# Another order of the stages of four batches in the software-pipelined loop of a two-block Flamingo layer

## The chip, the cores and the metric

The kernel runs on one core of a Trainium2 chip. The metric is device time in microseconds (us): the median of several runs. The core has five engines that run their own instruction streams and meet only at semaphores: TensorE (PE in the rows, PEld for its weight loads), VectorE (DVE), ScalarE (ACT), GpSimd (POOL) and SyncE (SP), which here only issues DMAs. A wait written on an engine holds everything that stands behind it in that engine's stream.

## The reference

Two blocks over x of 32 batches x 256 tokens x 256 features, with a context of 77 rows per batch:

```python
x = x + tanh(g_xattn[0]) * xattn0(layernorm(x), ctx)   # q, k, v projections, relu scores, relu output
x = x + tanh(g_ffn[0])   * ffn0(layernorm(x))          # 256 -> 1024 -> 1024 -> 256, weights +1 or -1
x = x + tanh(g_xattn[1]) * xattn1(layernorm(x), ctx)   # argmax over ctx picks memory rows, then 16-head softmax
x = x + tanh(g_ffn[1])   * ffn1(layernorm(x))          # shared gated MLP + top 8 of 64 experts, capacity 128
```

The experts see the tokens of all batches, in order, and each takes its first 128.

## The kernel before, in words

The work is cut by batch. Each batch goes through four stages: A is the first attention, B the first feed-forward net, C the second attention, D the router, the shared MLP and the table of rows for the experts. An expert phase follows that reads this table, one expert after another, and adds into the output with indirect DMAs.

The stages of four batches run side by side. Each engine has a function `body(n)` that issues its part of A for one batch, B for another, C for a third, D for a fourth; `m, c, d, e` stand for batches n+1, n-1, n-2, n-3. `body` is run in a hardware loop (`Fori(4, NB - 1)`), and written out at both ends, where `on(...)` leaves out what doesn't exist. The order of the calls inside `body` is the order of the engine's stream, written by hand; no planner moves anything. The steps named below (with their lines on the engine that matters):

- A: `a_kv`, `a_vals`, `a_q`, `a_s`, `a_sv` on PE and ACT, `a_l` and `a_x1` on DVE, then layer norm 1 (`ln_sums`, `ln_moments`, `ln_coef` on POOL at L766, `ln_shift` on DVE, `ln_norm` on ACT). Its normed rows are split into a high and a low f16 part (`high`, `low`) and turned by a DMA transpose (`turn(1)`, L463).
- B: `b_l0` (L1288), `b_l1` (L1306), `b_l2` (L1322) on PE. ACT makes the high part, DVE the low part (L1798) of each. The accumulators are `bank[0]` and `bank[1]`, shared with `d_gu`. `b_x2` on DVE (L1812) makes x2, then layer norm 2, which is turned on PE by `across(2)` (L1224).
- C: `c_qp`, `c_am` (scores for the argmax), `c_argmax` on DVE (L1825 to L1836, it writes `hot`), `c_cnt` on PE (L1350, it reads `hot`), `c_counts` and `c_values` on DVE, `c_vb` on PE (L1377). Then eight groups of logits `c_lg(0..7)` on PE (L1370); DVE takes the maxima `c_max`, ACT the exponentials `c_exp` and the high part `c_phi`, DVE the low part `c_plo`. `turn_p(0..3)` (L474) transposes the probabilities by DMA, `c_av(0..3)` (L1393) uses them, `c_norm` on DVE divides. `across(4)` turns the result, `c_wc` projects it, `c_x3` makes x3, and layer norm 3 follows.
- D: `d_route`, `d_gu(0..3)`, `d_cp`, `d_dn` on PE; `d_max`, `d_gu`, `d_choose`, `d_ac`, `d_pos`, `d_slots`, `d_x4` on DVE. `d_slots` (L1939 to L1951) writes the table slots; SP's `pass_rows` (L485) copies the rows into `xs`; POOL's `scatter('a'..'p')` (L722) writes 16 indirect DMAs per batch. The last batch has `scatter_last` (the same line) and then 64 `add_out` (L859), one per expert.

At the end SP also loads the experts' weights between the last bodies: `load_held` (L575) four times after each of `body(NB - 2)`, `body(NB - 1)`, `body(NB)` and `body(NB + 1)`, and three more (L572) after `body(NB - 1)`. All of SP's DMAs stand in one queue.

## Time and profile before

| | before |
|---|---|
| median of 3 runs | 1708.49 us (1707.98 to 1712.31) |
| the profiled execution | 1710.62 us, its span 1708.9 us |
| PE, PEld busy | 90%, 77% |
| DVE, ACT, POOL busy | 77%, 60%, 59% |

The span has three parts. Up to about 209 us the pipeline fills; from there to about 1330 us it turns over one batch per period; then it drains, and from about 1500 us the experts run. Each number of a row is from one profiled execution. In the rows a duration of PE includes its pipeline; the step from one start to the next is what PE spends.

### The profile page before, as it was taken

What the parts mean: (1) busy time and instruction counts of PE and PEld (TensorE: products, weight loads), DVE (VectorE), ACT (ScalarE), POOL (GpSimd) and SP (SyncE); (2) the same over time, 40 slices, a digit from 0 to 9 for tenths busy, and PEclk for the clock granted to TensorE, in tenths of its full rate; (3) what the DMA queues carried; (4) which work ended last, traced back from release to release, by engine and by line L of the source; (5) the groups of instructions that cost most, each with busy time, mean ns of one, the idle gap of its engine ahead of it and who ended that gap; (6) DMA issues with size and microseconds to landing.
All of it is one profiled execution on the core that took longest, in us unless ns stands there. A gap on an engine that the chain in (4) does not pass through costs nothing.

```text
span 1708.9 us, 50224 instructions
## 1 busy us (share of the span) xinstructions
PE 1533.9 (90%) x15780; PEld 1308.4 (77%) x15780; DVE 1312.4 (77%) x4611; ACT 1018.1 (60%) x2789; POOL 1006.8 (59%) x1517
## 2 busy tenths in 40 slices
PE   2879999999999999999999999999999986478885
PEld 1768888888888888888888888888888865367774
DVE  5468888888888888888888888888888865456564
ACT  2456666666666666666666666666666653334443
POOL 3114566666666666666666666666666644365554
PEclk8989999999999999999999999999999997799998
DMA  7624444444433333433333333333333334558886
GB/s 224 190 55 101 101 102 100 93 98 99 87 74 79 84 82 83 92 77 77 80 84 80 84 77 77 77 80 81 80 81 77 91 67 111 126 139 207 201 196 129
DMA packets 382151, 176.21 MB, mean 103 GB/s; under 512 B 310175, under 2 KB 371561, under 8 KB 382104
## 3 DMA queue, kind: packets, MB, share of 16 engines
q1 hardware_dynamic: 348312, 156.45, 38.8%
q0 software_dynamic: 33792, 19.17, 6.6%
q8 instruction: 24, 0.39, 0.1%
q14 instruction: 23, 0.19, 0.0%
HBM read 51.63 MB, written 111.84 MB: 96 GB/s over the span
## 4 chain that ended last, share of the span: by engine, by line
PE 62%; DMA 14%; issue 8%; DVE 7%; ACT 4%; POOL 3%; SPq 1%; POOLq 0%; DVEq 0%; ACTq 0%
PE bank L1306 24%; PE bank L1200 9%; DMA out<-h_h,aid 9%; PE ps_yo L1200 7%; PE ps_yo L1322 3%; PE bank L1288 3%; DMA pt<-p_hl 3%; PE ps_m L1200 2%; PE ps_pt L1200 2%; PE ps_lg L1370 2%; PE ps_pt L1272 2%; ACT p L977 2%; POOL table L722 2%; PE ps_pt L1265 1%; PE ps_tr L1200 1%
## 5 line engine op out<-in xcount | busy, mean ns | idle before, releaser
L722 POOL DMA_INDIRECT table<-xs,slot x496 | 511.7, 1032 | 189.5 <-issue 158.3
L769 POOL TENSOR_TENSOR rs<-nt,minushalf 128x2 f32<-128x2 f32 x128 | 95.6, 747 | 311.4 <-DVE nt L1756 310.9
L977 ACT ACTIVATE p<-ps_lg,rmax 128x77 f32<-128x77 f32 x1024 | 248.6, 335 | 50.9 <-DVE rmax L1868 49.4
L1306 PE MATMUL bank<-h_h,held 128*128 128x256 f16 x2048 | 266.2, 273 | 1.4 <-DVE h_l L1798 1.1
L1306 PE MATMUL bank<-h_l,held 128*128 128x256 f16 x2048 | 265.7, 273 | 0.0
L1306 PEld LDWEIGHTS bank<-h_l,held 128*128 128x128 f16 x2048 | 200.6, 98 | 23.4
L1306 PEld LDWEIGHTS bank<-h_h,held 128*128 128x128 f16 x2048 | 195.4, 98 | 27.6 <-issue 1.6
L1798 DVE SCALAR_TENSOR_TENSOR h_l<-bank,h_h 128x512 f16<-128x512 f32 x256 | 172.7, 684 | 33.3 <-ACT h_h L954 23.8
L949 ACT ACTIVATE h_h<-bank 128x512 f16<-128x512 f32 x128 | 76.4, 597 | 156.1 <-PE bank L1288 156.1
L1200 PE MATMUL bank<-xt,gu_h 128*128 128x256 f16 x1024 | 157.1, 277 | 3.1 <-DVE ac L1964 2.9
L1288 PE MATMUL bank<-xt,held 128*128 128x256 f16 x1024 | 134.1, 282 | 22.8 <-DMA xt<-rows_hl 13.4
L1868 DVE TENSOR_REDUCE rmax<-ps_lg 128x4 f32<-128x308 f32 x256 | 120.6, 476 | 43.8 <-PE ps_lg L1370 43.4
L859 POOL DMA_INDIRECT out<-h_h,aid x64 | 98.7, 1543 | 85.9 <-DVE aid L2183 72.3
L1288 PEld LDWEIGHTS bank<-xt,held 128*128 128x128 f16 x1024 | 98.1, 101 | 39.5 <-DMA xt<-rows_hl 14.4
L1200 PEld LDWEIGHTS bank<-xt,gu_h 128*128 128x128 f16 x1024 | 94.3, 99 | 29.8 <-DVE ac L1964 16.4
L1322 PE MATMUL ps_yo<-held,h_h 128*128 128x256 f16 x512 | 114.3, 272 | 0.6 <-DVE h_l L1798 0.6
L1322 PE MATMUL ps_yo<-held,h_l 128*128 128x256 f16 x512 | 114.3, 270 | 0.0
L1873 DVE TENSOR_TENSOR p_hl<-p,p_hl 128x640 f16<-128x640 f32 x128 | 105.8, 827 | 0.6 <-ACT p_hl L984 0.3
L893 ACT ACTIVATE xn<-x,nb,rs 128x256 f32<-128x256 f32 x128 | 69.9, 593 | 59.6 <-DVE nb L1761 59.6
L1742 DVE BATCH_NORM_STATS2 stats<-x 128x6 f32<-128x256 f32 x256 | 95.3, 414 | 12.9 <-DMA x<-in_x 9.5
L954 ACT ACTIVATE h_h<-bank 128x512 f16<-128x512 f32 x128 | 77.3, 604 | 41.9 <-PE bank L1306 41.2
L1200 PE MATMUL bank<-xt,gu_l 128*128 128x256 f16 x512 | 99.2, 276 | 0.0
(271 smaller groups left out, 3884.8 us busy)
## 6 DMA issues: line engine op xcount, KB each, us to landing
ew<-in_e_wts SPq DMA_DIRECT2D x48, 384.0 KB, 3.9
table<-xg SPq DMA_DIRECT2D x8, 1284.0 KB, 14.8
xg<-table SPq DMA_DIRECT2D x64, 160.5 KB, 3.4
xs<-xr SPq DMA_DIRECT2D x31, 320.0 KB, 2.8
x<-in_x SPq DMA_DIRECT2D x32, 256.0 KB, 2.8
out<-x SPq DMA_DIRECT2D x32, 256.0 KB
table<-xs,slot POOLq DMA_INDIRECT x496
held<-in_e_wts SPq DMA_DIRECT2D x16, 384.0 KB, 5.0
```

The source lines that it names most:

```text
L722: return g.indirect_dma_start(out=table, out_offset=bass.IndirectOffsetOnAxis(ap=slots[:, t, k:k + 1], axis=0), in_=rows[:, t, :], in_offs ...
L769: g.tensor_tensor(rs[i][:, :], nt[i][:, 0, :], minushalf[:, :], ALU.pow).then_inc(ln_root[i], 1)
L859: g.indirect_dma_start(out=out, out_offset=bass.IndirectOffsetOnAxis(ap=aid[u][:, 0:1], axis=0), in_=ey[u][:, :], in_offset=None, bounds_c ...
L977: ins = a.activation(p32[r % 2][:, h * S2:(h + 1) * S2], ps_lg[:, g_, h % HB * S2:(h % HB + 1) * S2], ACT.Exp, bias=rmax[r % 2][:, h:h + 1])
L1200: ins = mm(out_, s_, m_, start=(start and i == 0), stop=(stop and i == len(seq) - 1))
L1288: ins = mm(four(bank[j % 2])[:, m % 2], s_, m_, start=(k == 0), stop=(k == 3))
L1306: ins = mm(two(bank[j % 2])[:, m % 2, :], wb1[:, k, m * P:(m + 1) * P], hp[:, k, :], start=(i == 0 and k == 0), stop=(i == 1 and k == FK - 1))
L1322: ins = mm(two(ps_yo)[:, t, :], hp[:, k, t * P:(t + 1) * P], wb2[:, k, :], start=(i == 0 and k == 0), stop=(i == 1 and k == FK - 1))
L1742: last = v.bn_stats(stats[i][:, t, :], src[:, t, :])
L1798: v.scalar_tensor_tensor(hl[:, 2 * j:2 * j + 2, :], two(bank[j % 2]), 0.0, hh[:, 2 * j:2 * j + 2, :], ALU.max, ALU.subtract).then_inc(lo.s ...
L1868: v.tensor_reduce(rmax[r % 2][:, g_ * HB:(g_ + 1) * HB], ps_lg[:, g_, 0:HB * S2].rearrange("p (h k) -> p h k", k=S2), AX, ALU.max, negate= ...
L1873: v.tensor_tensor(p_hl[r % 2][:, 1, :], p32[r % 2][:, :], p_hl[r % 2][:, 0, :], ALU.subtract).then_inc(p_lo.sem, 1)
```

## The change

Nothing is computed differently and nothing is added: every call stands in its stream once per batch as before, at another place. The bodies of DVE, ACT and POOL also begin at another point of the cycle, which moves calls between the loop and the code written out ahead of it and behind it (those ahead are left out below). DVE's tail for the last batch, written out before, is now `body(NB + 2)` with what `body(NB + 1)` holds for it. PE's and SP's code behind the loop is unchanged.

```diff
@@ -527,13 +527,13 @@
                              xg[1][:, :].unsqueeze(1).to_broadcast([P, len(es), TW])).then_inc(table_dma, 16)
 
             def body(n):
-                p, m, c, d, e = n + 2, n + 1, n - 1, n - 2, n - 3
-                if on(e):
-                    pass_rows(e)
+                m, c, d, e = n + 1, n - 1, n - 2, n - 3
                 if on(m) and not early(m):
                     load_x(m)
-                if on(d):
-                    turn_p(2, d)
+                if on(e):
+                    store_x4(e)
+                if on(m) and not early(m):
+                    load_ctx(m)
                 if on(n) and past(n):
                     turn(1, n)
                 if on(d):
@@ -544,13 +544,13 @@
                     turn(3, d)
                 if on(m) and not early(m):
                     turn_x(m)
-                if on(p) and not early(p):
-                    load_ctx(p)
-                if on(e):
-                    store_x4(e)
                 if on(c):
                     turn_p(0, c)
+                if on(d):
+                    pass_rows(d)
+                if on(c):
                     turn_p(1, c)
+                    turn_p(2, c)
 
             sp.wait_ge(bools_ok, 1)
             load_split(9)
@@ -796,36 +796,25 @@
             def body(n):
                 m, c, d, e = n + 1, n - 1, n - 2, n - 3
                 if on(n):
-                    ln_coef(1, n)
-                if on(c):
-                    stack_keys(c)
-                if on(d):
-                    keep_x2(d)
-                if on(e):
-                    scatter('a', e)
-                    scatter('b', e)
-                    scatter('c', e)
-                    scatter('d', e)
-                    scatter('e', e)
-                if on(c):
-                    ln_coef(2, c)
-                if on(n):
                     keep_x1(n)
                 if on(e):
-                    scatter('f', e)
                     scatter('g', e)
-                    scatter('h', e)
                 if on(m):
                     ln_coef(0, m)
+                if on(e):
+                    scatter('h', e)
                 if on(d):
                     ln_coef(3, d)
+                if on(m):
+                    ln_norm(m)
                 if on(n):
                     take_ctx(n)
                 if on(m):
                     split_ctx(m)
-                    ln_norm(m)
                 if on(n):
                     take_keys(n)
+                if on(c):
+                    keep_x2(c)
...
@@ -835,6 +824,18 @@
...
                     scatter('p', e)
+                if on(m):
+                    ln_coef(1, m)
+                if on(d):
+                    scatter('a', d)
+                    scatter('b', d)
+                    scatter('c', d)
+                    scatter('d', d)
+                    scatter('e', d)
+                    scatter('f', d)
+                if on(n):
+                    ln_coef(2, n)
+                    stack_keys(n)
@@ -1013,43 +1014,22 @@
             def body(n):
...
                 m, c, d, e = n + 1, n - 1, n - 2, n - 3
                 if on(d):
-                    c_exp(2, d)
-                if on(n):
-                    a_q(n)
-                if on(d):
-                    c_exp(3, d)
+                    c_exp(4, d)
                 if on(e):
-                    d_ac(0, e)
-                if on(d):
-                    c_phi(1, d)
-                if on(e):
-                    d_ac(1, e)
-                if on(n):
-                    a_s(n)
-                if on(e):
-                    d_gu(2, e)
-                if on(d):
-                    c_exp(4, d)
-                if on(n):
-                    a_sv(n)
-                if on(e):
-                    d_gu(3, e)
+                    d_ac(3, e)
                 if on(d):
                     c_exp(5, d)
-                if on(e):
-                    d_ac(2, e)
-                    d_ac(3, e)
-                if on(d):
                     c_phi(2, d)
+                if on(c):
+                    b_l1(2, c)
+                if on(n):
+                    ln_norm(1, n, x1, xn[1])
+                if on(d):
                     c_exp(6, d)
-                if on(c):
-                    b_l1(2, c)
-                if on(n):
-                    ln_norm(1, n, x1, xn[1])
+                if on(n):
+                    high(1, n, xn[1][:, :, :])
                 if on(d):
                     c_exp(7, d)
-                if on(n):
-                    high(1, n, xn[1][:, :, :])
                 if on(c):
                     b_l1(3, c)
@@ -1074,40 +1054,56 @@
...
-                if on(c):
-                    c_stack(c)
                 if on(n):
                     b_l1(0, n)
                 if isinstance(n, int) and n == 0:
                     split_high(FOR_C)
                 if on(c):
+                    c_stack(c)
                     c_vb(c)
+                if on(n):
+                    b_l1(1, n)
+                if on(c):
                     c_exp(0, c)
-                if on(n):
-                    b_l1(1, n)
-                if on(c):
-                    c_exp(1, c)
                 if on(n) and early(m):
                     tr_high(m)
                 if on(m):
                     a_vals(m)
+                    a_kv(m)
+                if on(c):
+                    c_exp(1, c)
                 if on(d):
                     d_gu(0, d)
+                    d_route(d)
+                    d_gu(1, d)
+                if on(c):
+                    c_exp(2, c)
+                if on(m):
+                    a_q(m)
+                if on(d):
+                    d_ac(0, d)
                 if on(c):
                     c_phi(0, c)
                 if on(m):
-                    a_kv(m)
-                if on(d):
-                    d_route(d)
-                    d_gu(1, d)
+                    a_s(m)
+                if on(d):
+                    d_ac(1, d)
+                    d_gu(2, d)
+                if on(c):
+                    c_exp(3, c)
+                if on(d):
+                    d_gu(3, d)
+                if on(m):
+                    a_sv(m)
+                if on(c):
+                    c_phi(1, c)
+                if on(d):
+                    d_ac(2, d)
@@ -1459,44 +1461,44 @@
...
             def body(n):
                 m, c, d, e = n + 1, n - 1, n - 2, n - 3
-                if on(d):
-                    c_lg(2, d)
                 if on(e):
                     d_gu(0, e)
                 if on(d):
-                    c_lg(3, d)
+                    c_lg(2, d)
                 if on(e):
                     d_route(e)
                     d_gu(1, e)
+                if on(d):
+                    c_lg(3, d)
                 if on(n):
                     a_q(n)
                 if on(e):
                     d_gu(2, e)
+                if on(n):
+                    a_s(n)
+                if on(d):
+                    c_lg(4, d)
+                if on(e):
                     d_cp(e)
-                if on(d):
-                    c_lg(4, d)
-                if on(n):
-                    a_s(n)
+                    d_gu(3, e)
+                if on(n):
+                    a_sv(n)
+                if on(d):
+                    c_lg(5, d)
+                if on(c):
+                    b_l1(4, c)
+                    b_l1(5, c)
+                if on(d):
+                    c_lg(6, d)
+                if on(c):
+                    b_l1(6, c)
+                if on(d):
+                    c_lg(7, d)
                 if on(e):
-                    d_gu(3, e)
-                if on(d):
-                    c_lg(5, d)
-                if on(n):
-                    a_sv(n)
-                if on(c):
-                    b_l1(4, c)
-                if on(d):
-                    c_lg(6, d)
-                if on(c):
-                    b_l1(5, c)
-                    b_l1(6, c)
+                    d_dn(0, e)
                 if on(d):
                     c_av(0, d)
                 if on(e):
-                    d_dn(0, e)
-                if on(d):
-                    c_lg(7, d)
-                if on(e):
                     d_dn(1, e)
                 if on(c):
@@ -1530,14 +1532,14 @@
...
                 if on(n):
                     b_l1(1, n)
+                if on(c):
+                    c_cnt(c)
+                if on(n):
                     b_l1(2, n)
-                if on(c):
-                    c_cnt(c)
-                if on(n):
                     b_l1(3, n)
                 if on(c):
+                    c_vb(c)
                     c_lg(0, c)
-                    c_vb(c)
                     c_lg(1, c)
@@ -1979,79 +1981,12 @@
...
-                    c_plo(0, d)
-                if on(e):
-                    d_gu(1, e)
-                    d_ac(0, e)
-                    d_pos(e)
-                if on(d):
...
-                if on(e):
-                    d_slots(e)
-                if on(d):
-                    c_max(7, d)
+                if on(d):
                     c_norm(0, d)
-                if on(c):
-                    b_l1(2, c)
                 if on(e):
                     d_x4(e)
+                if on(c):
+                    b_l1(2, c)
@@ -2066,31 +2001,97 @@
                     c_norm(1, d)
                 if on(c):
                     b_x2(c)
+                    ln_sums(2, c, x2, x2_ok)
                 if on(d):
                     c_norm(2, d)
                 if on(c):
-                    ln_sums(2, c, x2, x2_ok)
                     ln_moments(2, c)
                 if on(n):
                     b_l0(0, n)
+                if on(d):
+                    c_norm(3, d)
                 if on(c):
                     ln_shift(2, c)
-                if on(d):
-                    c_norm(3, d)
                 if on(n):
                     b_l0(1, n)
                 if on(d):
                     low(4, d, att[:, :, :])
+                if on(n):
+                    b_l0(2, n)
                 if on(c):
                     low(2, c, xn[2][:, :, :])
                 if on(n):
-                    b_l0(2, n)
                     b_l0(3, n)
                 if on(d):
                     c_x3(d)
                     ln_sums(3, d, x3, x3_ok)
+                    ln_moments(3, d)
                 if on(c):
                     c_qp(c)
+                if on(d):
+                    ln_shift(3, d)
+                if on(c):
+                    c_argmax(c)
+                    c_counts(c)
+                if on(d):
+                    low(3, d, xr[:, :, 0:D])
+                if on(c):
+                    c_values(c)
+                    c_max(0, c)
+                if on(n):
...
+                if on(c):
+                    c_max(1, c)
+                if on(n) and early(m):
+                    tr_low(m)
+                if on(m):
+                    a_v(m)
+                if on(n):
+                    b_l1(1, n)
+                if on(c):
+                    c_max(2, c)
+                if on(d):
+                    d_max(d)
+                    d_gu(0, d)
+                    d_gu(1, d)
+                    d_choose(d)
+                if on(c):
+                    c_max(3, c)
+                    c_plo(0, c)
+                if on(d):
+                    d_ac(0, d)
+                if on(m):
+                    a_l(m)
+                if on(d):
+                    d_ac(1, d)
+                    d_gu(2, d)
+                    d_gu(3, d)
+                if on(m):
+                    a_x1(m)
+                if on(c):
+                    c_max(4, c)
+                    c_max(5, c)
+                if on(d):
+                    d_ac(2, d)
+                    d_pos(d)
+                if on(m):
+                    ln_sums(1, m, x1, x1_ok)
+                if on(d):
+                    d_ac(3, d)
+                if on(m):
+                    ln_moments(1, m)
+                if on(c):
+                    c_plo(1, c)
+                    c_plo(2, c)
+                if on(m):
+                    ln_shift(1, m)
+                if on(d):
+                    d_slots(d)
+                if on(c):
+                    c_max(6, c)
+                    c_max(7, c)
 
@@ -2145,22 +2168,7 @@
             body(NB - 1)
             body(NB)
             body(NB + 1)
-            ln_moments(3, NB - 1)
-            ln_shift(3, NB - 1)
-            low(3, NB - 1, xr[:, :, 0:D])
-            d_max(NB - 1)
-            d_gu(0, NB - 1)
...
-            d_pos(NB - 1)
-            d_slots(NB - 1)
-            d_ac(1, NB - 1)
...
-            d_x4(NB - 1)
+            body(NB + 2)
```

## Rows read from the trace of the kernel before

**Rows 1.** Busy time by window: us, PE, PEld, DVE, ACT, POOL, clock, DMA.

```profile
608.00:1038.00 430.00, 421.58 (x4610) 361.28 (x4609) 366.40 (x1290) 288.51 (x800) 285.11 (x450) 1.00 0.38 81
```

**Rows 2.** `b_x2` on DVE, L1812: duration in ns, then when it started.

```profile
L1812 DVE SCALAR_TENSOR_TENSOR x<-ps_yo,sc,x_kept x1: 750/750/750, 209.0 to 209.0; 128x512 f32<-128x512 f32 x1
...
L1812 DVE SCALAR_TENSOR_TENSOR x<-ps_yo,sc,x_kept x1: 751/751/751, 1287.3 to 1287.3; 128x512 f32<-128x512 f32 x1
L1812 DVE SCALAR_TENSOR_TENSOR x<-ps_yo,sc,x_kept x1: 750/750/750, 1330.1 to 1330.1; 128x512 f32<-128x512 f32 x1
```

**Rows 3.** PE's weight loads, 608 to 1038 us: who they waited for, us, times, longest.

```profile
PEld ps_lg L1370 <- ACT p L977: 4.2, 10, 0.4
...
PEld ps_yo L1224 <- ACT xn L893: 2.4, 9, 0.3
PEld ps_lg L1370 <- issue: 2.2, 10, 0.2
```

**Rows 4.** The argmax path, first from the chain of work, then PE and DVE in time.

```profile
652.34 0.43 PE ps_tr L1200 x12
652.77 3.49 PE bank L1306 x32
...
81.87 0.24 PE L1200 MATMUL ps_tr<-cx_h,qp_h 128*128 128x77 f16 x2
...
82.51 0.24 DVE L1825 MAX8 am<-ps_tr 128x8 f32<-128x77 f32 x1 [0.87 <-issue]
...
610.58 0.25 DVE L1825 MAX8 am<-ps_tr 128x8 f32<-128x77 f32 x1
...
611.78 0.62 DVE L1836 TENSOR_SCALAR hot<-iota_k,amf 128x77 f16<-128x77 f32 x2
...
L1836 DVE TENSOR_SCALAR hot<-iota_k,amf x64: 246/263/562, 83.7 to 1440.2; 128x77 f16<-128x77 f32 x64
```

**Rows 5.** From x2 to the turned rows of layer norm 2, DVE and PE in time.

```profile
641.81 0.75 DVE L1812 SCALAR_TENSOR_TENSOR x<-ps_yo,sc,x_kept 128x512 f32<-128x512 f32 x1
642.48 0.20 DVE L1879 RECIPROCAL rden<-ps_m 128x8 f32<-128x8 f32 x1
...
642.92 0.74 DVE L1742 BATCH_NORM_STATS2 stats<-x 128x6 f32<-128x256 f32 x2
...
646.41 0.66 PE L1224 MATMUL ps_yo<-ident,xn 128*128 128x128 f32 x4
```

**Rows 6.** The transposes of the probabilities: SP's issue, PE's use, time to landing.

```profile
640.00 1.33 SPq L474 DMA_TRANSPOSE pt<-p_hl x1
...
643.87 0.54 PE L1393 MATMUL ps_m<-vb,pt 128*128 128x34 f16 x15
...
DMA to landing us min/median/max: 3.3/3.4/4.8
```

**Rows 7.** The first drained body: SP's load, the copy behind it, then PE's waits.

```profile
1360.08 2.28 SPq L575 DMA_DIRECT2D held<-in_e_wts  x4
...
1362.54 7.11 DMA xs<-xr
...
1381.30 1.11 PE L1224 MATMUL ps_m<-ident,att 128*128 128x128 f32 x4 [4.51 <-DVE att L1881]
...
1429.95 1.11 PE L1224 MATMUL ps_m<-ident,att 128*128 128x128 f32 x4 [5.46 <-DVE att L1881]
```

**Rows 8.** The last batch's slots on DVE, then POOL's last scatter and first add.

```profile
1495.80 0.28 DVE L1939 SCALAR_TENSOR_TENSOR kept<-pos,chosen 128x128 f32<-128x128 f32 x1
...
1497.18 0.17 DVE L1951 TENSOR_SCALAR slot_z<-v 128x16 int32<-128x16 f32 x1
...
1500.64 0.42 DVE L1968 TENSOR_TENSOR ac_l<-ac,ac_h 128x256 f16<-128x256 f32 x1 [0.48 <-ACT ac_h L1011]
...
1498.15 0.98 POOL L722 DMA_INDIRECT table<-xs_z,slot_z  x1 [6.44 <-DVE slot_z L1951]
...
1518.82 1.59 POOL L859 DMA_INDIRECT out<-h_h,aid  x1 [0.30 <-issue]
```

129 lines of the change are left out of this document (50 added, 79 removed).

## The prediction, made before the changed kernel was run

> **What bounds the kernel now.** I read the busy time by window first [rows 1]. In 430 us of the loop TensorE is busy 421.58 at a granted clock of 1.00, that is 2.4 GHz; VectorE is busy 366.40, ScalarE and GpSimd 285 to 289. So TensorE sets the pace, and a new order can win only what TensorE waits, unless it makes VectorE late. The period comes next [rows 2]: x2 is made at 209.0 and, 26 batches later, at 1330.1, so 43.12 us each on the mean; the last undisturbed period is 1330.1 - 1287.3 = 42.8 us. Then TensorE's waits [rows 3]. Each is short: 4.2 us in ten batches on ScalarE's exponentials ahead of `c_lg(2)`, 2.2 ahead of the other logits, 2.4 on the normed rows of layer norm 2. The rest of my numbers come from the order in time, since a wait that a new order makes can't be seen in a list of the old ones. Behind the loop two waits stand out, 4.51 and 5.46 us [rows 7].
>
> The method: the same calls remain, so TensorE's own work is unchanged. For each place where TensorE meets another engine I compare the path through the other engines with the work that TensorE has meanwhile.
>
> **Loop, what is gained.** `d_gu(0)` now stands ahead of `c_lg(2)`. The exponentials that `c_lg(2)` needs run under its twelve matmuls, so the wait of 4.2 / 10 = 0.42 us per batch goes [rows 3]. It can't win more; if what is late next (the DVE low part of `b_l1(0)`, which frees the bank for `d_gu(0)`) takes its place, it wins nothing. I take 0.42. `c_vb` and `c_cnt` now stand ahead of `c_lg(0)`, which waited on the stacked queries: of the 2.2 / 10 = 0.22 us I take 0.12, an estimate of about half, bounds 0 and 0.22.
>
> **Loop, what is lost: the argmax.** `c_cnt` moves from behind `b_l1(2)` to ahead of it. From the first matmul of `c_am` to the first MAX8 it takes 82.51 - 81.87 = 0.64 us. From there to the end of `hot` it takes 611.78 + 0.62 - 610.58 = 1.82 us. Together 2.46 us. TensorE meanwhile has `c_am`, 0.43, and half of the chain's 3.49 us for `b_l1(1)` and `b_l1(2)`, 1.75: 2.18 us [rows 4]. So `c_cnt` waits 2.46 - 2.18 = 0.28 us per batch where it had 1.47 us to spare. The shift of layer norm 3 stands ahead of the argmax still, but its moments are now made ahead of `c_qp`, so I count nothing for it. Bounds: nothing, if the path is somewhat faster than I add it; 0.8 if both halves of `hot` take the longest duration seen, 0.562 each, and not 0.31 [rows 4].
>
> The trace shows `hot` at 0.246 to 0.562 us for one and the same shape [rows 4]. GpSimd's normalisation of the next batch, `ln_norm`, now stands directly behind `ln_coef(3)` and so beside the argmax; before, shorter copies stood there. The Trainium skill (GPSIMD Engine Reference, Specifications) says that GpSimd shares its SBUF interfaces with VectorE, with contention for some forms of VectorE's instructions. By that rule the argmax gets slower here, toward the upper bound; by the median row it doesn't. The rule is a rival below.
>
> **Loop, what is lost: x2 to layer norm 2.** x2 starts at 641.81 and TensorE turns the normed rows at 646.41, 4.60 us later; TensorE waits for them, so this path counts fully [rows 3, 5]. Now `ln_sums(2)` comes directly behind x2. It started 1.11 us after x2's start, and can't start before x2's end at 0.75; I take 0.25 us of gain (ceiling 0.36). But `c_norm(2)`, 642.92 - 642.48 = 0.44 us [rows 5], now stands between the sums and the moments, where nothing waits that it could fill. Net +0.19 us. `c_norm(3)` also comes ahead of the shift; it fits into the time that VectorE waits for GpSimd's root there, so I count it at nothing, 0.44 if that cover is gone.
>
> **Loop, what has cover.** SP's `turn_p(2)` waits for `c_av(0)`, which now comes behind `d_dn(0)`, and holds up `load_x`, `load_ctx`, `store_x4` and `turn(1)` behind it. `pass_rows` stands ahead of `turn_p(1)` and holds that until the last scatter has landed. The transposes land 3.4 us after their issue. The tightest, `turn_p(3)`, is issued at 640.00 and used at 643.87, so 0.47 us to spare, and no step ahead of it gets longer by more than that in my walk [rows 6]. `d_x4` ahead of `b_l1(2)` on VectorE puts `low(1)` and so `turn(1)` some 0.6 us later, with about 1 us of cover.
>
> Sum per batch: -0.42 - 0.12 + 0.28 + 0.19 = -0.07 us, and over 27 periods -2 us. With every gain at its best and no loss (-0.42 - 0.22 - 0.36) it is -1.0 us a batch, -27 us; with no gain and the losses at their bounds (0.8 + 0.44 + 0.44) +1.7 us, +45 us. These ends need all of the steps wrong at once; one step wrong by 0.3 us moves the time by 8 us, and that I take for the range.
>
> **Behind the loop: the slots of the last batch.** This is the surest term. The two slot instructions of the last batch end at 1497.18 + 0.17 = 1497.35. GpSimd waits 6.44 us for them, then issues 16 scatters and, with no gap but its issue, the first add at 1518.82; the 64 adds then run to the end [rows 8]. So the end moves with the slots. In the new `body(NB + 1)` VectorE does `d_slots` behind all four `d_gu` and `d_ac(3)`, and not behind the second `d_gu`. Before, the last `d_ac` ends at 1500.64 + 0.42 = 1501.06, and the slots take 1497.35 - 1495.80 = 1.55 [rows 8]: 1502.6. The second `d_gu`, two instructions of about 0.42 us, now stands ahead of `d_choose` and brings the chain of `d_gu` forward by about 0.85. So the slots come at about 1501.8, +4.4 us; bounds +3 and +5.3.
>
> **Behind the loop: the rows and the weights.** In the old order `pass_rows` stood behind `load_held`: issued at 1362.54, its copy landed only 7.11 us later, the scatters started late, `ln_coef(2)` stood behind five of them on GpSimd, and TensorE waited 4.51 us at `across(4)`; one body later 5.46 us [rows 7]. Now `pass_rows` comes ahead of the loads, so this cause is gone. But `turn(1)` and `turn_p(3)` now stand behind them. The loads had drained at 1362.54 + 7.11 = 1369.65, 9.6 us after 1360.08. `load_held` is now issued about 5.5 us ahead of the point where `b_l0(0)` needs `turn(1)`, so TensorE waits about 4 us there. In the next body seven loads stand ahead of `turn_p(3)`, and `c_av(3)` waits in the same way. I set the exchange at +0.4 us for the three bodies together; bounds -10 (both waits simply go) and +6.
>
> **The sum.** -2 + 4.4 + 0.4 = +2.8 us. The filling of the pipeline keeps its order on TensorE but for two calls; I count it at nothing, plus or minus 2. The profiled execution took 1710.62 us, its span 1708.9 and 1.7 around it, and is 2.13 above the median 1708.49. So 1713.4 for such an execution and 1711.3 as a median; I say 1711.
>
> **The rivals.**
> - *The loop gains as laid out* (0.27). `c_cnt` doesn't wait and VectorE has room around x2: -0.42 - 0.12 + 0.1 a batch is -12 us, plus 4.8 behind the loop: about 1701. For it: TensorE waits least on what was moved. Against it: 2.46 against 2.18 us at `c_cnt`.
> - *VectorE becomes late between `d_dn` and x2* (0.20). The wait for `d_dn(1)` now stands ahead of `b_l1(2)`, `low(1)`, `b_l1(3)`, `c_plo(3)`, the sums of the next batch and x2; by my walk it reaches x2 with about 0.2 us to spare. From 0.2 us on every delay moves TensorE's path to `across(2)`, and 0.4 us of it is +11 us: with 2.8, about 1722. This is the one on the slower side.
> - *The argmax beside GpSimd* (0.08). `hot` at its longest adds 0.5 us at `c_cnt`: 27 x 0.5 = +13 us, about 1724. The rule of the Trainium skill above speaks for it.
> - *The two waits behind the loop simply go* (0.08). The loads don't delay the transposes enough to matter: -10, about 1701.
> - *The order doesn't matter* (inside my forecast): TensorE's work fills the period whatever the order, and only the slots count: about 1713.
>
> The forecast, 1711 with its own range 1705 to 1717, has 0.37. The 80% range takes in the rivals on both sides to their centres: 1699 to 1723. A measurement here can tell about 0.3%, 5 us, from no change: under 1703.4 is faster, over 1713.6 slower. Faster: the two gaining rivals hold 0.35, about four fifths of that below 1703.4: 0.28. Slower: the two losing rivals, 0.28, and a sixth of the forecast, 0.06: 0.34. Same: the rest, 0.38.
>
> **What the new profile would show.** No wait for ScalarE at `c_lg(2)`; a wait of some 0.3 us at `c_cnt` for `hot`; x2 to `across(2)` at 4.8 us and not 4.60; an undisturbed period of 42.6 to 42.9 us. Behind the loop: the 5.46 us wait at `across(4)` gone, waits for `turn(1)` or `turn_p(3)` in their place, and 4 us more from the last `d_route` to `slot_z`. I am wrong if the period moves by more than 0.3 us either way, which would mean a path that I took to have cover, or if the slots don't move the first add.

## The result, and the profile after

The changed kernel is slower: 1768.03 us (median of 4 runs, 1762.06 to 1770.75) against 1708.24 for the kernel before beside it; the ratio is 1.0347, interval 1.0308 to 1.0386. I had said 1711 us and a range to 1723. The busy times of the engines hardly move; the first line is of the page, the second of the busy time by window (us, then PE, PEld, DVE, ACT, POOL, clock, DMA share, GB/s), four steady batches:

```profile
PE 1535.7 (87%) x15780; PEld 1322.6 (75%) x15780; DVE 1319.6 (75%) x4611; ACT 1026.0 (58%) x2789; POOL 1008.3 (57%) x1517
...
1204.50:1380.00 175.50, 167.36 (x1845) 145.66 (x1845) 147.92 (x516) 116.19 (x320) 114.15 (x181) 1.00 0.38 78
```

TensorE's matmuls leave 8.1 us of 175.5 idle at a granted clock of 1.00, where they left 8.4 us of 430 [rows 1]. The starts of x2, as in [rows 2] (now L1814), give the period:

```profile
L1814 DVE SCALAR_TENSOR_TENSOR x<-ps_yo,sc,x_kept x1: 750/750/750, 1336.2 to 1336.2; 128x512 f32<-128x512 f32 x1
...
L1814 DVE SCALAR_TENSOR_TENSOR x<-ps_yo,sc,x_kept x1: 751/751/751, 1380.0 to 1380.0; 128x512 f32<-128x512 f32 x1
```

The four steady periods up to the second row, 1204.5 to 1380.0, mean 43.9 us; before it was 42.8 [rows 2]. The 60 us between the two spans (1769.0 and 1708.9) split so:

| stretch (x2 of batches 3, 10, 29) | before | after | more |
|---|---|---|---|
| up to x2 of batch 3 | 209.0 | 209.2 | 0.2 |
| batches 3 to 10 | 304.4 | 326.9 | 22.5 |
| batches 10 to 29 | 816.7 | 843.9 | 27.2 |
| behind x2 of batch 29 | 378.8 | 389.0 | 10.2 |

In the 26 periods 27 to 29 us are the longer steady period, some 15 belong to the first seven periods beyond that, and some 7 to single long bodies: one that starts at 1113.4 takes 47.3 us. What TensorE waited for in those first seven (209.2 to 536.1; us in total, times, longest) is above all two DMAs of SP's queue:

```profile
PE ps_m L1395 <- DMA pt<-p_hl: 8.8, 5, 2.4
PE bank L1290 <- DMA xt<-rows_hl: 7.8, 7, 2.0
```

The first is the turned probabilities at `c_av`, where the kernel before waits 5.4 us in its first seven; the second is the turned rows at `b_l0(0)`, for which it doesn't wait there. TensorE's waits in the four steady batches:

```profile
PE bank L1290 <- DMA xt<-rows_hl: 3.4, 4, 1.1
PE ps_tr L1352 <- DVE hot L1838: 2.1, 4, 0.5
PE ps_yo L1226 <- ACT xn L894: 1.6, 4, 0.6
PE bank L1290 <- DVE h_l L1800: 0.7, 4, 0.2
```

These are waits of matmuls; those of [rows 3] are of weight loads, which run ahead of them. Of matmuls' waits the kernel before has one kind in four steady batches (1158.8 to 1330.1):

```profile
PE bank L1288 <- DVE h_l L1798: 1.8, 4, 0.5
```

The weight loads' wait for ScalarE at `c_lg(2)` [rows 3] is gone. In its place stand the turned rows at `b_l0(0)`, 0.85 us a batch, `hot` at `c_cnt`, 0.52, and the normed rows at `across(2)`, 0.4. The last path, answering [rows 5], DVE and PE in time:

```profile
1248.40 0.75 DVE L1814 SCALAR_TENSOR_TENSOR x<-ps_yo,sc,x_kept 128x512 f32<-128x512 f32 x1 [0.27 <-issue]
...
1251.36 0.69 DVE L1800 SCALAR_TENSOR_TENSOR h_l<-bank,h_h 128x512 f16<-128x512 f32 x1 [0.48 <-ACT h_h L950]
...
1252.43 0.41 DVE L1763 TENSOR_TENSOR nb<-nt,rs 128x2 f32<-128x2 f32 x1
...
1254.01 0.66 PE L1226 MATMUL ps_yo<-ident,xn 128*128 128x128 f32 x4 [0.42 <-ACT xn L894]
```

x2 to `across(2)` is 5.61 us and not 4.60. `nb`, two elements a lane, takes 0.41 us here and ends at 1252.84; GpSimd's copy `x_kept` beside it ends at 1252.81. SP's issues around `turn(1)` (L463): the three plain DMAs stand directly ahead of it now, and `b_l0(0)` starts 4.27 us behind its issue, at 1249.64, after a wait of 0.91.

```profile
1239.14 3.60 SPq L474 DMA_TRANSPOSE pt<-p_hl  x2
1243.36 0.41 SPq L433 DMA_DIRECT2D x<-in_x  x1
1244.14 0.40 SPq L501 DMA_DIRECT2D out<-x  x1
1244.77 0.39 SPq L439 DMA_DIRECT2D ctx<-in_ctxT  x1
1245.37 1.27 SPq L463 DMA_TRANSPOSE xt<-rows_hl  x1
...
1249.64 1.92 PE L1290 MATMUL bank<-xt,held 128*128 128x256 f16 x16 [0.91 <-DMA xt<-rows_hl]
```

The argmax path, answering [rows 4], on DVE, with what GpSimd does beside it, and PE's wait:

```profile
1261.37 0.45 DVE L1835 CAST amf<-ami 128x2 f32<-128x2 uint32 x1
1261.86 0.69 DVE L1838 TENSOR_SCALAR hot<-iota_k,amf 128x77 f16<-128x77 f32 x2
...
1260.02 1.08 POOL L783 TENSOR_SCALAR xn<-x,rs,nb 128x256 f32<-128x256 f32 x2
...
1261.25 1.08 POOL L789 TENSOR_SCALAR xh<-x,rs,nb 128x256 f16<-128x256 f32 x2
...
1262.61 0.25 PE L1352 MATMUL ps_tr<-hot,ones 128*128 128x77 f16 x2 [0.52 <-DVE hot L1838]
```

The last batch's slots and the first add, answering [rows 8]:

```profile
1557.18 0.17 DVE L1953 TENSOR_SCALAR slot_z<-v 128x16 int32<-128x16 f32 x1
...
1558.14 0.97 POOL L722 DMA_INDIRECT table<-xs_z,slot_z  x1 [10.22 <-DVE slot_z L1953]
...
1578.57 1.58 POOL L860 DMA_INDIRECT out<-h_h,aid  x1 [0.30 <-issue]
```

The last x2 stands at 1473.2, before at 1421.4. So the slots come 84.0 us behind it where it was 75.8, and the first add follows them.

### The profile page after: what moved, and what is told of

It reads as the page before. It is cut to its first block, busy times and chain, and to the rows that moved or that the text cites. A ratio compares the mean times of both kernels' runs of the same rounds, so it can differ in the third digit from the quotient of the medians.

```text
span 1769.0 us, 50088 instructions
## 1 busy us (share of the span) xinstructions
PE 1535.7 (87%) x15780; PEld 1322.6 (75%) x15780; DVE 1319.6 (75%) x4611; ACT 1026.0 (58%) x2789; POOL 1008.3 (57%) x1517
## 4 chain that ended last, share of the span: by engine, by line
PE 30%; issue 23%; POOL 16%; DVE 15%; DMA 11%; ACT 2%; SPq 1%; POOLq 1%; DVEq 0%; ACTq 0%
POOL table L722 11%; PE bank L1202 9%; DMA out<-h_h,aid 8%; PE bank L1308 7%; PE ps_pt L1202 3%; POOL rs L769 3%; DVE p_hl L1875 2%; PE ps_pt L1274 2%; PE ps_tr L1202 2%; PE ps_pt L1267 2%; DVE rmax L1870 1%; DMA xt<-rows_hl 1%; DVE stats L1744 1%; PE ps_lg L1372 1%; DVE ac_l L1970 1%
## 5 line engine op out<-in xcount | busy, mean ns | idle before, releaser
L722 POOL DMA_INDIRECT table<-xs,slot x496 | 500.2, 1009 | 202.3 <-issue 175.2
L769 POOL TENSOR_TENSOR rs<-nt,minushalf 128x2 f32<-128x2 f32 x128 | 107.7, 841 | 374.5 <-DVE nt L1758 373.6
L950 ACT ACTIVATE h_h<-bank 128x512 f16<-128x512 f32 x128 | 76.0, 594 | 206.1 <-PE bank L1290 205.7
L1290 PE MATMUL bank<-xt,held 128*128 128x256 f16 x1024 | 141.0, 291 | 52.8 <-DMA xt<-rows_hl 48.5
L1870 DVE TENSOR_REDUCE rmax<-ps_lg 128x4 f32<-128x308 f32 x256 | 115.9, 474 | 76.3 <-PE ps_lg L1372 76.3
L1395 PEld LDWEIGHTS ps_m<-vb,pt 128*128 128x128 f16 x1920 | 65.4, 97 | 45.3 <-issue 18.1
L1395 PE MATMUL ps_m<-vb,pt 128*128 128x34 f16 (+1 forms) x1920 | 70.5, 183 | 32.9 <-DMA pt<-p_hl 23.5
```

Of the source, the lines that this page charges most:

```text
L722: return g.indirect_dma_start(out=table, out_offset=bass.IndirectOffsetOnAxis(ap=slots[:, t, k:k + 1], axis=0), in_=rows[:, t, :], in_offs ...
L769: g.tensor_tensor(rs[i][:, :], nt[i][:, 0, :], minushalf[:, :], ALU.pow).then_inc(ln_root[i], 1)
L1290: ins = mm(four(bank[j % 2])[:, m % 2], s_, m_, start=(k == 0), stop=(k == 3))
L1395: ins = mm(ps_m[:, h0 * VW:(h1 + 1) * VW], pt[r % 2][:, half, k, :], vb[:, mine, of, :], start=(k == 0 and i == 0), stop=(k == PC - 1 and ...
L1870: v.tensor_reduce(rmax[r % 2][:, g_ * HB:(g_ + 1) * HB], ps_lg[:, g_, 0:HB * S2].rearrange("p (h k) -> p h k", k=S2), AX, ALU.max, negate= ...
```

## The experiments

TensorE's order, VectorE's, GpSimd's and SP's were changed back, alone and together, or brought alone into the kernel before. In the table "steady" is the usual step from x2 to x2 from batch 10 on, "26 periods" the time from x2 of batch 3 to that of batch 29 in the profiled execution, "behind" what follows it. Ratios are to the kernel before in the same comparison.

| kernel | ratio, interval | steady | 26 periods | behind |
|---|---|---|---|---|
| before | 1 | 42.8 | 1121.1 | 378.8 |
| after | 1.0347, 1.0308 to 1.0386 | 43.9 | 1170.8 | 389.0 |
| e1 after, old SP | 1.0464, 1.0440 to 1.0489 | 44.65 | 1181.4 | 395.3 |
| e2 before, new SP | 1.0137, 1.0110 to 1.0163 | 43.4 | 1147.4 | 378.0 |
| e3 store late | 1.0243, 1.0220 to 1.0266 | 43.9 | 1159.2 | 385.1 |
| e4 shift first | 1.0339, 1.0309 to 1.0369 | 44.0 | 1169.2 | 386.0 |
| e5 both | 1.0231, 1.0197 to 1.0266 | 44.0 | 1156.9 | 382.9 |
| e6 `c_cnt` back | 1.0373, 1.0352 to 1.0394 | 44.15 | 1173.9 | 388.7 |
| e7 e5 and e6 | 1.0302, 1.0270 to 1.0334 | 44.25 | 1161.2 | 383.0 |
| e8 before, two of PE's exchanges | 1.0074, 1.0056 to 1.0091 | 43.25 | 1132.5 | 374.8 |
| e9 e5, keys back | 1.0148, 1.0131 to 1.0165 | 43.1 | 1140.0 | 386.0 |
| e10 e9, norm back | 1.0060, 1.0037 to 1.0083 | 42.5 | 1131.0 | 383.6 |
| e11 before, keys new | 1.0100, 1.0080 to 1.0119 | 43.8 | 1139.6 | 375.0 |
| e12 e10, `c_cnt`, `c_vb`, slots back | 1.0208, 1.0184 to 1.0232 | 43.5 | 1154.1 | 375.7 |
| f1 after, keys and norm back | 1.0210, 1.0179 to 1.0241 | 43.2 | 1150.3 | 379.0 |
| f2 before, norm new | 1.0034, 1.0021 to 1.0048 | 43.15 | 1131.5 | 372.0 |
| f3 e10, slots, scatters | 0.9985, 0.9971 to 0.9999 | 42.9 | 1121.0 | 375.9 |
| f4 f3, load early | 0.9974, 0.9959 to 0.9989 | 42.9 | 1119.9 | 373.2 |

**First round: SP's queue or VectorE's order?** e1 and e2 exchange SP's whole `body` between the two kernels. e3 and e4 each change one thing in the changed kernel:

```diff
 SP, e3 and e5:
-                if on(e):
-                    store_x4(e)
-                if on(m) and not early(m):
-                    load_ctx(m)
                 if on(n) and past(n):
                     turn(1, n)
                 if on(d):
                     turn_p(3, d)
+                if on(e):
+                    store_x4(e)
+                if on(m) and not early(m):
+                    load_ctx(m)
...
 VectorE, e4 and e5:
-                if on(d):
-                    c_norm(3, d)
                 if on(c):
                     ln_shift(2, c)
+                if on(d):
+                    c_norm(3, d)
```

> The changed kernel with SP's order of before, all else as changed. Theory Q (the queue): of the 60 us most come because load_x, store_x4 and load_ctx, 0.6 MB, are now issued directly ahead of turn(1) and turn_p(3), whose rows land 4.7 us after issue instead of 3.0, so that TensorE waits for them at b_l0(0) and c_av(3). Q expects 1768 down to 1720 to 1735 us, an undisturbed period back to about 43.1, and no wait of TensorE for DMA at b_l0(0). Theory V (VectorE's order around layer norm 2): the late part is ln_shift(2) behind c_norm(3) and b_l0(0); V expects 1760 to 1768, since VectorE's order is unchanged here.

Slower still, 1791.32 us. The expectation fell: SP's old order doesn't fit the other engines' new one. Its steady batches show waits for turned rows and for the normed rows at once; I haven't traced how one makes the other.

> The kernel before with only SP's order of the change. Q expects 1708 up to 1735 to 1750 us: the queue alone does it, and turn(1) lands over 4 us after its issue. V expects no more than 1713, since no other engine's order is touched.

1734.90 us: SP's order as a whole costs 1.4% in the old surroundings, at the lower edge of what was expected. No run takes the three plain DMAs apart from the rest of it here.

> The changed kernel with store_x4 and load_ctx moved behind turn(1) and turn_p(3); load_x stays ahead of them. Q expects about two thirds of its gain, 1735 to 1750 us: two of the three transfers no longer stand ahead of the transposes. V expects 1765 or more.

1755.87 us. That is 12 us by the medians, 18 by the ratios and 13 by the spans, where 18 to 33 were expected; and of the 11.6 us that the loop gains, 8.9 lie in the first seven periods. The steady waits in four batches show why:

```profile
PE ps_yo L1226 <- ACT xn L894: 4.0, 4, 1.0
PE ps_tr L1352 <- DVE hot L1838: 2.1, 4, 0.5
PE bank L1290 <- DVE h_l L1800: 1.9, 4, 0.5
```

The wait for turned rows is gone and the period stays at 43.9: the normed rows have taken it over, with 1.0 us a batch. In the same batches one tiny instruction of VectorE on their path has grown, `nb`:

```profile
1242.26 1.01 DVE L1763 TENSOR_TENSOR nb<-nt,rs 128x2 f32<-128x2 f32 x1
```

It took 0.41 in the changed kernel and takes 0.16 in the kernel before. What lengthens it shows in the second and third rounds.

> The changed kernel with VectorE's ln_shift(2) ahead of c_norm(3) again, one pair of calls exchanged. V expects 1768 down by 0.5 to 1.0 us a batch, to 1742 to 1755 us, and x2 to across(2) back from 5.6 to about 4.8 us. Q expects at most 5 us less, since after the exchange TensorE still waits for turn(1) at b_l0(0).

1770.02 us, nothing, and a slightly longer period. V as I had put it falls.

**Second round: do the two stand in for each other?** e6 and e7 put `c_cnt` behind `b_l1(2)` again, in `body` and ahead of the loop. e8 makes in the kernel before the two exchanges that I had booked as gains.

> The changed kernel with both edits of the last call at once: store_x4 and load_ctx behind turn(1) and turn_p(3), and VectorE's ln_shift(2) ahead of c_norm(3). Alone the first gave 12 us, all of it before 500 us, and the second nothing. Theory S (one wait stands in for the other): in the steady loop two paths are late by the same amount, the turned rows (0.85 us a batch of TensorE's waits) and layer norm 2 at across(2) (1.0 us a batch once the rows are in time), so that only both edits together shorten the period. S expects an undisturbed period of 43.1 to 43.3 instead of 43.9 and 1730 to 1742 us. Theory A (the effects only add): 1755, period 43.9.

1747.73 us and a period of 44.0. S falls too: with the rows in time and the shift first, TensorE now waits for `att` at `across(4)`. But here the cause can be seen. DVE, POOL and PE of one batch, in time:

```profile
1234.45 1.11 DVE L1763 TENSOR_TENSOR nb<-nt,rs 128x2 f32<-128x2 f32 x1 [0.25 <-POOL rs L769]
...
1234.40 0.43 POOL L713 TENSOR_TENSOR kst<-kr_x,pairmask 96x154 f16<-96x154 f16 x1
1234.80 0.18 POOL L673 TENSOR_TENSOR pool_pad<-pad_in 128x1 f32<-128x1 f32 x1
1234.94 0.60 POOL L756 COPY x_kept<-x 128x512 f32<-128x512 f32 x1
...
1236.06 0.66 PE L1226 MATMUL ps_m<-ident,att 128*128 128x128 f32 x4 [0.75 <-DVE att L1883]
```

`nb` is an instruction of two elements a lane and takes 0.16 us elsewhere. Here it takes 1.11: it starts 0.05 us behind `kst` and ends at 1235.56, when the copy ends (1235.54). The change has put `stack_keys` directly behind `ln_coef(2)`, and the same root that frees `nb` frees `kst`. The Trainium skill (SBUF — State Buffer, Who interferes with whom) says that VectorE and GpSimd share a pair of SBUF ports as an exclusive lock, that a VectorE instruction with two SBUF inputs contends with GpSimd's reads, and that whichever is issued first blocks the other entirely. These rows agree, and what holds `nb` up is all three instructions of GpSimd that stand in line, not the first alone.

> The changed kernel with c_cnt behind b_l1(2) on TensorE again. TensorE waits 0.52 us a batch for hot at c_cnt. If that wait adds to the period, the undisturbed period goes from 43.9 to 43.4 and the time to 1752 to 1757 us. If the other two late paths set the period (S), they take the 0.5 us over and the period stays at 43.8 to 43.9, the time at 1764 to 1770 us.

1773.76 us, no better than the changed kernel (the intervals overlap), with a period 0.3 us longer. The wait at `c_cnt` goes, and the next, `c_vb`, waits 0.65 us for `vc`, which is made from the counts.

> The changed kernel with all three edits: store_x4 and load_ctx late, ln_shift(2) ahead of c_norm(3), c_cnt behind b_l1(2). S expects the three waits to go together: undisturbed period 42.6 to 42.8, as before or a little better, and 1712 to 1725 us, of which some 10 are behind the loop. If something else than these three sets the period, it stays above 43.2 and the time above 1735.

1757.46 us: all three waits that I had named were edited and the time is 10 us above e5. `PE ps_tr L1379 <- DVE vc L1860` holds 0.65 us a batch, `att` another 0.75.

> The kernel before with only the two exchanges on TensorE that I had booked as gains: d_gu(0) ahead of c_lg(2), and c_vb ahead of c_lg(0) in the loop. As booked: 0.54 us a batch, 1708 down to about 1694, period 42.3. If what is late next takes the wait over (VectorE's low part of b_l1(0), or the paths that are late behind it), the time stays within 4 us of 1708.

1720.78 us, a loss of 0.7% where I had booked a gain. The waits at `c_lg(2)` have gone, and in four batches matmuls (PE) and weight loads (PEld) show

```profile
PE bank L1288 <- DVE h_l L1797: 1.9, 4, 0.5
PE bank L1200 <- DVE ac L1963: 1.1, 4, 0.3
...
PEld bank L1200 <- DVE h_l L1797: 1.7, 4, 0.4
```

The first was there before (1.8). The last is new: `d_gu(0)` now waits 0.4 us a batch for VectorE's low part `h_l`, which stands behind the maxima of logits that come later, since `c_vb` is ahead of them. That is what the exponentials had cost. `ac`, which frees the bank for a later part of `d_gu`, also comes later; I read that from VectorE's order, where the maxima of `c_lg(2)` still stand ahead of `d_gu(0)`, and no run tests it.

**Third round: GpSimd's order.** e9 to e11 move calls of GpSimd alone, e12 adds the rest:

```diff
 e9, on top of e5 (e11 is the reverse, in the kernel before):
                 if on(m):
                     ln_coef(1, m)
+                if on(n):
+                    stack_keys(n)
                 if on(d):
                     scatter('a', d)
...
                 if on(n):
                     ln_coef(2, n)
-                    stack_keys(n)
...
 e10, on top of e9 (f2 is the reverse, in the kernel before):
-                if on(m):
-                    ln_norm(m)
                 if on(n):
                     take_ctx(n)
                 if on(m):
                     split_ctx(m)
+                    ln_norm(m)
```

> The pair of e5 (store_x4 and load_ctx late, ln_shift(2) ahead of c_norm(3)) and GpSimd's stack_keys at its place of before, ahead of the scatters, and no more directly behind ln_coef(2). Theory P (GpSimd's copies hold up VectorE's small instructions): in e5 the last nb of ln_shift(2) took 1.11 us where the kernel before shows 0.16, from the start of stack_keys' kst to the end of keep_x1's copy, and TensorE then waited 0.75 us for att. P expects nb back at 0.16 us, the wait for att at across(4) gone, an undisturbed period of 43.2 to 43.4 instead of 44.0, and 1722 to 1732 us. Theory S2 (some further late path stands behind it): nb gets short but the period stays at 43.8 or more and the time above 1742.

1729.76 us, period 43.1, and the wait for `att` gone from the steady batches. P holds. The same place:

```profile
1259.28 0.16 DVE L1764 TENSOR_TENSOR nb<-nt,rs 128x2 f32<-128x2 f32 x1
...
1258.53 0.72 POOL L769 TENSOR_TENSOR rs<-nt,minushalf 128x2 f32<-128x2 f32 x1 [0.97 <-DVE nt L1759]
1259.23 0.18 POOL L673 TENSOR_TENSOR pool_pad<-pad_in 128x1 f32<-128x1 f32 x1
1259.37 0.60 POOL L756 COPY x_kept<-x 128x512 f32<-128x512 f32 x1
```

Here `nb` starts 0.05 us behind the pad and is done before the copy matters: the pad alone doesn't hold it. One call in another place on an engine that is 58% busy is worth 0.9 us a batch.

> e9 and GpSimd's ln_norm behind split_ctx again, as before, so that it no longer runs beside the argmax. P expects amf's CAST at 0.17 us instead of 0.46 to 0.49, the wait at c_cnt down from 0.52 to about 0.2 us, the period 0.3 us below e9 (42.9 to 43.1) and 1712 to 1724 us. If the argmax's length doesn't matter, the same as e9 within 4 us.

1715.98 us and a steady period of 42.5, shorter than expected and than the 42.8 of the kernel before. The cast is short again, 0.169 to 0.172 us in the loop where e9 has 0.450 to 0.484, and TensorE no longer waits at `c_cnt`:

```profile
L1835 DVE CAST amf<-ami x4: 171/171/171, 1176.0 to 1303.4; 128x2 f32<-128x2 uint32 x4
```

> The kernel before with one call of GpSimd moved: stack_keys directly behind ln_coef(2), where the change has it. P expects nb at about 1.1 us in one of three and not 0.16 us, TensorE waiting some 0.7 us a batch at across(4), the undisturbed period at 43.4 to 43.6 instead of 42.8 and 1725 to 1735 us. If moved copies of 0.4 us cost nothing, as my prediction had it, 1706 to 1712 us.

1721.97 us, period 43.8: 1.0 us a batch, more than P expected, though without the single long bodies, so that the sum is a little under its range. The rows repeat e5's (DVE, POOL, and PE's wait in four batches):

```profile
1220.42 1.11 DVE L1760 TENSOR_TENSOR nb<-nt,rs 128x2 f32<-128x2 f32 x1 [0.26 <-POOL rs L769]
...
1220.37 0.43 POOL L713 TENSOR_TENSOR kst<-kr_x,pairmask 96x154 f16<-96x154 f16 x1
...
PE ps_m L1223 <- DVE att L1880: 3.0, 4, 0.8
```

> e10 and c_cnt behind b_l1(2), c_vb behind c_lg(0) on TensorE, and VectorE's slots of the last batch behind the second d_gu instead of the fourth. In the loop I expect no wait at c_cnt or c_vb and a period of 42.7 to 42.9, as before. Behind the loop the slots should come 5 to 8 us earlier: slot_z at about 77 us after the last x2 instead of 84.0, and the first add with it. In all 1704 to 1716 us. If the slots are late for another reason than their place, slot_z stays at 82 or more.

1737.69 us: the expectation for the loop fell. With `c_cnt` and `c_vb` back on TensorE the period goes from 42.5 to 43.5, with a wait of 1.0 us for `vc` at `c_vb`. The order of the change on TensorE, with `c_cnt` early, is the better one here. The slots came as expected, 1528.2 - 1451.5 = 76.7 us behind the last x2 and not 84.0 (DVE, then POOL):

```profile
1528.17 0.17 DVE L1954 TENSOR_SCALAR slot_z<-v 128x16 int32<-128x16 f32 x1
...
1549.82 1.59 POOL L860 DMA_INDIRECT out<-h_h,aid  x1 [0.30 <-issue]
```

**Fourth round: what remains.** f3 is e10 with the slots' place of e12 and

```diff
 GpSimd:
                     scatter('d', d)
-                    scatter('e', d)
-                    scatter('f', d)
                 if on(n):
                     ln_coef(2, n)
...
                 if on(n):
                     keep_x1(n)
                 if on(e):
+                    scatter('e', e)
+                    scatter('f', e)
                     scatter('g', e)
```

> The changed kernel with only GpSimd's two calls back at their places of before (stack_keys ahead of the scatters, ln_norm behind split_ctx); SP's and VectorE's order as changed. P alone (GpSimd's order carries the loss of the steady loop): the undisturbed period at 42.5 to 42.9 instead of 43.9, and 1725 to 1740 us. P with Q (both needed, since the turned rows still land late): the period at 43.2 to 43.5, with a wait for DMA at b_l0(0) of 0.5 to 0.9 us, and 1742 to 1755 us.

1740.30 us, a period of about 43.2 and 1.1 us a batch of waiting for turned rows (4.3 in four): P with Q by the period and the wait, with a time at the border of the two. GpSimd's two calls alone give back 20.5 of the 49.7 us; the pair on SP and VectorE (e5) gives 13.9 alone and 19.3 on top of them (f1 to e10).

> The kernel before with one call of GpSimd moved: ln_norm ahead of take_ctx, where the change has it, beside the argmax. P expects amf's CAST at 0.45 us and not 0.17. c_cnt stands behind b_l1(2) here, with 1.5 us to spare, so TensorE shouldn't wait for hot; if only that wait counts, 1704 to 1712 us. If the argmax's 0.4 us reaches TensorE through VectorE's queue (the shift, the values, the first logits), the period rises by 0.2 to 0.4 us, 1712 to 1720.

1712.69 us, a loss of 0.3%. The cast came out at 0.192 us, not at 0.45, so this doesn't price the argmax. What TensorE waits for here, beyond what it did before, is GpSimd's `ctx_l`, which stands behind `ln_norm` now, and `ac` of VectorE, 0.3 us a batch each.

> e10 (SP and VectorE pair, GpSimd's two calls back) with the last batch's slots behind the second d_gu, and the scatters e and f behind keep_x1 instead of ahead of ln_coef(2). The slots are worth 7 us, as e12 showed. The two scatters give GpSimd's root 2.5 us of room: the body in which GpSimd's scatter queue stands still for some 4 us (about every seventh) should take 44 to 45.5 us instead of 46 to 48, 5 to 8 us in all. Sum 1700 to 1706 us, a little under the kernel before. If the still stand comes elsewhere then, only the slots' 7 us: 1708 to 1711.

1703.94 us. No steady body is longer than 43.6 us, and the 26 periods take 1121.0 us, as in the kernel before. What made single bodies long, in the changed kernel (POOL; PE then waits 2.67 us for xn):

```profile
1109.89 1.04 POOL L722 DMA_INDIRECT table<-xs,slot  x1 [0.30 <-issue]
1115.05 0.97 POOL L722 DMA_INDIRECT table<-xs,slot  x1 [4.12 <-issue]
...
1118.60 0.74 POOL L769 TENSOR_TENSOR rs<-nt,minushalf 128x2 f32<-128x2 f32 x1
...
1120.96 1.12 PE L1226 MATMUL ps_yo<-ident,xn 128*128 128x128 f32 x4 [2.67 <-ACT xn L894]
```

The scatters stand still for some 4 us once in seven batches; the kernel before has it too (3.14 us ahead of the scatter at 1073.44). In the changed kernel the root of layer norm 2 stands behind six of them, in f3 behind four. The price is that `ln_coef(0)` and `ln_norm` come later, beside the argmax in part: a wait for `hot` is back (1.4 us in four batches) and the period is 42.9, not 42.5.

The stand-still is only part of it. TensorE's granted clock fell to 0.50, that is 1.2 GHz, for 3.4 us five times and for 6.8 us once in the changed kernel's loop, each time around a single wait of TensorE of 1.8 to 3.1 us (other waits of that size, one of 2.7 us at 716 among them, left it at 1.00); three of the six lie at the scatters' stand-stills, the other three among the first bodies. In the loop of the kernel before, of e11 and of f3 it stayed at 1.00. The first row is from the changed kernel; the others are the 26 periods of e10 and of f3 (us, PE, PEld, DVE, ACT, POOL, clock, DMA, GB/s):

```profile
1120.60:1123.90 3.30, 2.94 (x14) 2.32 (x15) 1.98 (x3) 1.95 (x5) 2.61 (x4) 0.50 0.01 0
...
202.70:1333.70 1131.00, 1097.95 (x11992) 949.04 (x11988) 942.12 (x3354) 753.70 (x2080) 741.48 (x1170) 0.99 0.39 84
...
202.20:1323.20 1121.00, 1090.34 (x11994) 942.92 (x11993) 948.80 (x3354) 751.07 (x2080) 749.95 (x1170) 1.00 0.39 84
```

Of the 10 us that the 26 periods of f3 gain on e10, TensorE's busy time holds 7.6 (1097.95 to 1090.34), with the same calls in the same order, and its idle time the rest. 8.1 of the 10 lie in the first seven periods.

> f3 with load_x issued ahead of turn_p(1), one body earlier, as before, so that nothing stands directly ahead of turn(1) but the turned weights. Q expects the waits for turned rows at b_l0(0) to go: 0.3 us a batch in the steady loop and 1.4 us a batch in the first seven bodies, 8 to 15 us under f3. If the rows land late because of the two transposes turn_p(1) and turn_p(2) ahead of them and not because of load_x, the same as f3 within 4 us.

1701.16 us, ratio 0.9974 (at most 0.9989): this version beats both kernels, by little against the one before. Against f3 it is within 4 us. The wait for turned rows stays (1.5 us in four batches), so it was not `load_x` that made the rest of it. What did stays open.

## Why the prediction was wrong, by its steps

The step that failed is the walk through the loop, above all its treatment of VectorE around layer norm 2: durations of VectorE taken as fixed, and two covers (the turned rows, `c_norm(3)`) counted at nothing. The rival that pointed there, VectorE late around x2 (0.20), had the right sign and 11 us of a loss of 60. The signs that I had named for being wrong came true: the period moved by 1.06 us, not by less than 0.3.

- *The sum for the loop, -0.07 us a batch.* It was +1.06 in steady batches and +1.9 on the mean. The method was to compare each path into TensorE by the order of calls with the durations of [rows 3 to 5]. It took the durations of VectorE as given. Two of them changed with GpSimd's order: the last `nb` of layer norm 2, 0.16 to 0.41 (1.01 once the rows are in time, e3; 1.11 once the shift is first too, e5), and `amf`, 0.169 to 0.453 us. The edits that show it move one call each: `stack_keys` is worth 0.9 us a batch (e5 to e9) and 1.0 the other way round (e11), `ln_norm` 0.6 (e9 to e10).
- *"It fits into the time that VectorE waits for GpSimd's root there, so I count it at nothing, 0.44 if that cover is gone."* The cover was gone: `b_l0(0)`, which stands between, started late behind the late rows (0.48 us), then came `c_norm(3)`, then the shift. But e4 shows that the bound of 0.44 was no bound either: with the order mended `nb` takes up to 1.11 us beside GpSimd's row of instructions, and `att` pays.
- *x2 to `across(2)` at 4.8 us.* 5.61, for these two reasons.
- *`c_cnt`, +0.28, bound 0.8.* The wait was 0.52, inside the bound, and its cause was the rival that I gave 0.08, GpSimd beside the argmax, though by the cast more than by `hot`: e10 takes it away whole, so that a wait near my 0.28 would have been luck. What I didn't see is that an early `c_cnt` is itself a gain: putting it back costs 0.2 (e5 to e7) and, with `c_vb`, 1.0 us a batch (e10 to e12).
- *`d_gu(0)` ahead of `c_lg(2)`, -0.42.* The wait went, as said. With `c_vb` moved too, in the old surroundings, it is worth +0.45 a batch (e8). The condition that I named (VectorE's low part takes its place) was the case there, with the same 0.4 us, and `ac` came on top. The price was also high: 0.42 is the wait of a weight load. In the kernel before the matmul at 1177.33 starts 0.41 us behind the last one (1176.93) where the step is 0.12, so 0.29 was all that could be won. With GpSimd's two calls, the store and the shift mended the period is 42.5, 0.3 under before (e10); so what is left of the change does gain, together.
- *"No step ahead of it gets longer by more than that in my walk"*, "about 1 us of cover" for `turn(1)`. I looked at what holds SP up, and not at what SP issues directly ahead of the turned rows. The three plain DMAs take 2.0 us of issue there. SP's order alone costs 1.4% (e2), and moving two of them behind the transposes gives 12 to 18 us (e3), most of it in the first seven periods. The wait for turned probabilities there, 8.8 us against 5.4, falls to 3.6 in e3; I had given `turn_p(3)` 0.47 us to spare and looked at the steady batches only.
- *Single bodies.* I took [rows 2] as a period with disturbances of 1 to 2 us and didn't ask what a longer one would do to another order. That term was missing: 10 us (e10 to f3), net of a period that is 0.45 longer in f3. I had also taken TensorE's clock of 1.00 in [rows 1] as given. It fell to half for 24 us in all of the changed loop, which is 12 us of its full speed; how much of that lies in time that TensorE waited anyway isn't measured.
- *The slots, +4.4, bounds 3 and 5.3.* The mechanism was right, the size was 8.2; the slots' old place takes 7.3 back (e12). I had moved the slots behind the last `ac` of [rows 8] and counted the second `d_gu` as bringing that forward by 0.85. In the changed kernel `d_choose` itself stands behind that `d_gu`, and VectorE still waits for ScalarE between the parts.
- *The exchange behind the loop, +0.4.* The waits of 4.51 and 5.46 us for `att` at `across(4)` [rows 7] are gone (1.2 in two left of 10.6 in three). In their place stand waits for turned rows, as forecast: 7.1 in two at `b_l0(0)`, and at `c_av` 14.7 in two, where it was 8.1. x2 of the last batch comes 93.2 us behind x2 of batch 29, not 91.3: +1.9.
- *The range.* The ends that I had worked out reached to +45 us and were set aside since "all of the steps" would have to be wrong at once. They share causes (one queue, GpSimd's instructions beside VectorE's), so they did go wrong together: the loop's 1.9 us a batch is past the 1.7 of that end.

## What to carry to other kernels

An engine that is only half busy can still set the period when it shares something: for every call that is moved on GpSimd, write down which VectorE instruction becomes ready at the same event, and ask whether a tiny two-input instruction there could cost all that GpSimd has lined up, as `nb` did. When several waits of TensorE each look like the loss, taking away one or three of them proves nothing while the period stays; look for a short instruction that takes long. And for a moved DMA ask not only what holds it up but whose issue it now stands in front of. And read the granted clock in every stretch: a long wait in one body can cost more than its own length, as e10 and f3 show.

## What the runs showed of the hardware

- A 128x2 `TENSOR_TENSOR` of VectorE took 1.11 us and not 0.16 when it became ready 0.05 us behind a 0.43 us instruction of GpSimd. It didn't get in between that, a pad of 0.18 and the copy behind it, but came through as the copy ended (e5, e11; 24 of 26 batches of e11 show it). Behind the pad alone it took 0.16 us (e9).
- The cast of 128x2 numbers took 0.450 to 0.464 us in all 26 batches of the changed loop and 0.169 to 0.172 in the kernel before. The place of GpSimd's `ln_norm` alone makes the difference between e9 (0.450 to 0.484) and e10 (0.169 to 0.172).
- GpSimd's indirect DMAs, each some 1.0 us and 0.30 apart, stand still for 2.9 to 5.4 us in the loop (3.1 to 3.7 in the kernel before), and always at the same places of their count: ahead of the 114th, 227th and 340th, 113 apart, in all 18 kernels, whatever the order. A fourth stop, ahead of the 453rd, took 2.4 to 8.0 us. What it is stays open; it costs TensorE 0 to 3 us, by how many scatters stand ahead of what others wait for.
- TensorE's granted clock fell to 0.50 for 3.4 us (or twice that) around six single waits of 1.8 to 3.1 us in the changed kernel's loop, and not around four others of 1.9 to 2.7. In the kernel before, whose longest such waits were 1.5 and 1.6 us, it stayed at 1.00 there.
